# A CIN kernel with gathered embeddings: field rows sorted by pair of four dims, turned, and stored as one wheel per pair

## What was changed

The rows of a tile are sorted by pair on ScalarE (`rows_t`) before TensorE turns them, so that a turned block holds 32 fields x 4 dims of one pair. Each pair has its own wheel in DRAM with rows of 2 KB side by side, each block of 32 shifted by 4 fields more. `xb` holds shifts 1 to 4 and 17 to 20 instead of 0 to 7. Layer 1 has four full tiles of products (shifts 1 to 16 in all) and a fifth of 32 partitions with the squares, which ScalarE makes. Pair 0 of tile 0 is stored ahead of the others, from two queues. From tile 2 on a tile is turned at step 4*tile, its copy to `lines` stands first in ScalarE's step, and it is stored at the head of SyncE's step 4*tile; tile 1 is still turned at step 5, but behind group 2. Layer 1 stands in front of group 2 up to step 6 instead of 5.

```diff
-EIGHTS = 4
-STORES = EIGHTS + 1
-WHEEL = P128 + FIELDS // EIGHTS
+BLOCKS, TURN = 4, 4
+SHIFT = [1, 2, 3, 4, 17, 18, 19, 20]
+WHEEL = P128 + SHIFT[-1]
+PIECES = ([(FIELDS * b, TURN * b, FIELDS - TURN * b) for b in range(BLOCKS)]
+          + [(FIELDS * (b + 1) - TURN * b, 0, TURN * b) for b in range(1, BLOCKS)] + [(P128, 0, SHIFT[-1])])
+STORES = len(PIECES)
...
-        wheel = nc.dram_tensor("wheel", (2, WHEEL, ROW), F32, kind="Internal").ap()
+        wheel = nc.dram_tensor("wheel", (2, PPT, WHEEL, COLS), F32, kind="Internal").ap()
...
-        def turn_at(p, g):
-
-            if p == PPT + 1:
-                return 1 if g == 1 else None
-            tile = (p + 2) // PPT
-            return tile if g == 2 and (p + 2) % PPT == 0 and 2 <= tile < TILES else None
+        def turn_in(p):
+
+            return 1 if p == PPT + 1 else p // PPT if p % PPT == 0 and 2 <= p // PPT < TILES else None
+
+        def store_piece(eng, slot, j0, j1, piece):
+
+            row, field, count = piece
+            dst = wheel[slot, j0, row:, :]
+            dst = bass.AP(dst.tensor, dst.offset, [[P128, DPP * count], [WHEEL * COLS, j1 - j0], [1, P128]])
+            return eng.dma_start(dst, lines[DPP * field:DPP * (field + count), j0:j1, :])
...
-                    src = bass.AP(src.tensor, src.offset, [[ROW, P128], [ROW, GROUP], [1, COLS]])
...
+                src = bass.AP(src.tensor, src.offset, [[COLS, P128], [COLS, GROUP], [1, COLS]])
...
-                if t == PPT:
-                    store_lines(1)
-                if in_range(t):
-                    if j == 0:
-                        wait_stored(tile)
-                    if t < SLOTS:
-                        load_xb(t)
-                    if t > 0:
-                        load_x4(t)
-                    if t >= SLOTS:
-                        load_xb(t)
-                if turn_at(t, 2):
-                    store_lines(turn_at(t, 2))
+                if tile > 0 and tile < TILES and j == 0:
+                    store_lines(tile)
+                    wait_stored(tile)
+                if t == 1:
+                    wait_stored(0)
+                if 0 < t < PAIRS:
+                    if t >= SLOTS:
+                        load_x4(t)
+                    load_xb(t, 0)
+                    if t < DVE_PAIRS:
+                        load_x4(t)
+                    load_xb(t, 1)
+                    if DVE_PAIRS <= t < SLOTS:
+                        load_x4(t)
...
-            store_lines(0)
+            sp.wait_ge(lines_ready, 1)
+            for piece in PIECES[0:STORES:2]:
+                store_piece(sp, 0, 0, 1, piece).then_inc(first_stored, 16)
+            sp.wait_ge(first_stored, 16 * STORES)
+            for part in range(2):
+                load_xb(0, part)
+            store_lines(0, 1)
...
-                    pool.wait_ge(top_loaded[s], loads)
-                    pool.tensor_tensor(z1[:, slot, L1_FULL, :], x4[:, slot, :], xb[:, s, L1_FULL, :], ALU.mult)\
-                        .then_inc(z1_ready, 1)
...
+            def sort_rows(tile):
+
+                wait_gathered(act, tile)
+                wait(act, tile_turned, tile)
+                nc.scalar.activation(rows_t[:, :, :].rearrange("p j (m d) -> p j m d", d=DPP),
+                                     rows[:, tile % 2, :, :].rearrange("p m (j d) -> p j m d", d=DPP),
+                                     ACT.Copy).then_inc(rows_sorted, 1)
...
+            def squares(t):
+
+                wait_x4(act, t)
+                wait(act, l1_done, t - 1)
+                nc.scalar.activation(z1[0:FIELDS, t % 2, L1_FULL, :], x4[0:FIELDS, t % 2, :], ACT.Square)\
+                    .then_inc(squares_ready, 1)
...
+                if turn_in(p):
+                    copy_lines(turn_in(p))
                 if in_range(t1):
                     relu(0, tile + (j - 2) // PPT, (j - 2) % PPT, l1_done, t1 + 1, acc1, True)
...
-                for g in (1, 2):
-                    if turn_at(p, g):
-                        copy_lines(turn_at(p, g), 0)
-                        copy_lines(turn_at(p, g), 1)
+                if in_range(p - 1):
+                    squares(p - 1)
+                if turn_in(p + 1):
+                    sort_rows(turn_in(p + 1))
...
-                    if isinstance(tile, int) and p < PPT + 2:
+                    if p < PPT + 3:
 
                         if g == 2:
                             layer1(p - 2, j % 2)
...
-                    if turn_at(p, g):
-                        turn(turn_at(p, g))
+                    if turn_in(p) and g == (2 if p == PPT + 1 else 1):
+                        turn(turn_in(p))
```

More of the change, by code:

```diff
@@ L53 @@
 SLOTS = 5
-EIGHTS = 4
-STORES = EIGHTS + 1
-WHEEL = P128 + FIELDS // EIGHTS
-ROW = DIM * P128
+BLOCKS, TURN = 4, 4
[4 more added lines that the diff above has]
+STORES = len(PIECES)
 GATHER_LEAD = 2
@@ L118, in build_program @@
         rows4 = sb("rows4", [P128, DPP, 4, FIELDS])
-        lines = sb("lines", [P128, 2 * EIGHTS - 1, P128])
+        rows_t = sb("rows_t", [P128, PPT, P128])
+        lines = sb("lines", [P128, PPT, P128])
         ident = sb("ident", [P128, P128])
@@ L132, in build_program @@
         w0_sb = sb("w0_sb", [P128, L1_TILES, HID])
-        w0b_sb = sb("w0b_sb", [P128, L1_FULL - 1, HID])
+        w0b_sb = sb("w0b_sb", [P128, L1_FULL, HID])
         w1_sb = sb("w1_sb", [P128, 2 * MT, HID])
@@ L162, in build_program @@
         held_no, part_no = xb[:, 1, 0, 0:kinds[-1][0]], xb[:, 1, 1, 0:1]
-        rot0_rows = z[:, 1, :, :, :].rearrange("p s g n -> p (s g n)")[:, 0:DPP * WHEEL]\
+        rot0_rows = z[:, 1, :, :, :].rearrange("p s g n -> p (s g n)")[:, 0:DPP * (P128 + TURN)]\
             .rearrange("p (d w) -> p d w", d=DPP)
@@ L180, in build_program @@
         candidates = [xk[0][:, 0, :], xk[0][:, 1, :], xk[1][:, 0, :], xk[1][:, 1, :]]
-        rot0_ps = [xk[0][:, 0, :], xk[0][:, 1, :], xk[1][:, 0, :], xk[1][:, 1, :], acc[0][:, :]]
+        rot0_ps = [xk[0][:, 0, :], xk[0][:, 1, :], xk[1][:, 0, :], xk[1][:, 1, :]]
         x0_ps = acc[1][:, :]
@@ L208, in build_program @@
         rows_spread = sem("rows_spread")
+        rows_sorted = sem("rows_sorted")
         tile_turned = sem("tile_turned")
+        first_stored = sem("first_pair_stored")
         lines_ready = sem("lines_ready")
@@ L220, in build_program @@
         z1_ready = sem("z1_ready")
+        squares_ready = sem("squares_ready")
         l1_done = sem("l1_done")
@@ L306, in _, with load_xb, store_lines @@
                 sp.dma_start(dst, src).then_inc(tower_loaded, 16)
-            def load_xb(t):
+            def load_xb(t, part):
                 s = t % SLOTS
-                for v0, loaded, product in ((0, low_loaded[s], GROUPS - 1), (GROUP, top_loaded[s], GROUPS)):
-                    if t >= SLOTS:
-                        sp.wait_ge(z_ready[1], GROUPS * (t - SLOTS) + product)
-                    src = wheel[t // PPT % 2, v0:, COLS * (t % PPT):]
-                    src = bass.AP(src.tensor, src.offset, [[ROW, P128], [ROW, GROUP], [1, COLS]])
-                    sp.dma_start(xb[:, s, v0:v0 + GROUP, :], src).then_inc(loaded, 16)
+                v0, loaded, product = ((0, low_loaded[s], GROUPS - 1), (GROUP, top_loaded[s], GROUPS))[part]
+                if t >= SLOTS:
+                    sp.wait_ge(z_ready[1], GROUPS * (t - SLOTS) + product)
+                src = wheel[t // PPT % 2, t % PPT, SHIFT[v0]:, :]
+                src = bass.AP(src.tensor, src.offset, [[COLS, P128], [COLS, GROUP], [1, COLS]])
+                sp.dma_start(xb[:, s, v0:v0 + GROUP, :], src).then_inc(loaded, 16)
             def load_x4(t):
-                wait(sp, z1_ready, 2 * (t - 2) + 2)
-                src = wheel[t // PPT % 2, 0:FIELDS, COLS * (t % PPT):COLS * (t % PPT + 1)]
+                wait(sp, z1_ready, t - 1)
+                wait(sp, squares_ready, t - 1)
                 for q in range(4):
-                    sp.dma_start(x4[QUAD * q:QUAD * (q + 1), t % 2, :], src).then_inc(x4_loaded[t % 2], 16)
-            def store_lines(tile):
-                slot = tile % 2
+                    sp.dma_start(x4[QUAD * q:QUAD * (q + 1), t % 2, :], wheel[t // PPT % 2, t % PPT, 0:FIELDS, :])\
+                        .then_inc(x4_loaded[t % 2], 16)
+            def store_lines(tile, first_pair=0):
                 if tile >= 2:
@@ L335, in store_lines @@
                         wait_x4(sp, t)
[L336 to L343, removed]
+                sp.wait_ge(lines_ready, tile + 1)
+                for piece in PIECES:
+                    store_piece(sp, tile % 2, first_pair, PPT, piece).then_inc(wheel_stored[tile % 2], 16)
             def wait_stored(tile):
@@ L382, in gather @@
                 pool.wait_ge(ids_loaded[c], 16 * tile)
-                wait(pool, tile_turned, tile - 1)
+                wait(pool, rows_sorted, tile - 1)
                 pool.sem_inc(gather_let_go, 1)
@@ L433, in step @@
                     if t == DVE_PAIRS:
```

(81 more changed lines are left out.)

## What the kernel has to compute

```python
def _L0_rec_ref(embeddings, W0, W1, W2):
    x0 = embeddings                                   # (1024, 32, 16)
    xk = x0
    outs = []
    for W in (W0, W1, W2):                            # W0 (32,32,64), W1 and W2 (32,64,64)
        xk = jax.nn.relu(jnp.einsum('bmd,bhd,mhk->bkd', x0, xk, W))
        outs.append(jnp.sum(xk, axis=2))
    return jnp.concatenate(outs, axis=1)              # (1024, 192)
e = jnp.stack([tbl_0[ids[:, 0]], ..., tbl_31[ids[:, 31]]], axis=1)
z = _L0_rec_ref(e, L0_rec_W0, L0_rec_W1, L0_rec_W2)
h = jnp.concatenate([z.reshape(z.shape[0], -1), dense_ctx], axis=1)
h = jnp.maximum(h @ W_top1 + b_top1, 0.0)
h = jnp.maximum(h @ W_top2 + b_top2, 0.0)
y = h @ W_top3
```

## The kernel as it stood

| what | before |
| --- | --- |
| time, median of 3 | 697.78 us |
| time of the profiled execution | 697.86 us |
| its span in the trace | 696.1 us |
| TensorE busy (matmul) | 601.4 us, 86% |
| VectorE busy | 589.9 us, 85% |
| GpSimd busy | 476.9 us, 69% |
| ScalarE busy | 309.2 us, 44% |
| mean granted TensorE clock | 0.963 |
| DMA packets, MB, mean rate | 71595, 92.21 MB, 132 GB/s |

### Its profile

One profiled execution on the slowest core, in us unless ns is written; L12 is line 12 of the kernel. 1 busy time (PEld: TensorE's weight loads), 2 busy tenths in 40 slices (PEclk: granted clock), 3 DMA queues, 4 the chain that ended last, 5 costly groups with the idle time before them and its releaser, 6 DMA issues.

```text
span 696.1 us, 8529 instructions
## 1 busy us (share of the span) xinstructions
PE 601.4 (86%) x3134; PEld 268.2 (39%) x3134; DVE 589.9 (85%) x292; ACT 309.2 (44%) x547; POOL 476.9 (69%) x383
## 2 busy tenths in 40 slices
PE   7835970699999989898989899998999999999998
PEld 7723530243333333333433333333333333333443
DVE  5526990299999999999999999999999999999930
ACT  0302450055555555555555544554455555555412
POOL 7777850888888888888888888888894545420220
PEclk9976995699999999999999999999999999999999
DMA  9599218587677766786668766866676655400000
GB/s 295 130 224 244 45 33 194 134 194 152 139 141 173 172 140 140 164 170 126 131 147 172 142 136 135 188 135 127 137 186 134 137 134 136 112 1 0 1 1 0
DMA packets 71595, 92.21 MB, mean 132 GB/s; under 512 B 12241, under 2 KB 33697, under 8 KB 71426
## 3 DMA queue, kind: packets, MB, share of 16 engines
q1 hardware_dynamic: 63970, 89.71, 55.5%
q0 software_dynamic: 7584, 1.96, 3.8%
HBM read 82.72 MB, written 8.92 MB: 132 GB/s over the span
## 4 chain that ended last, share of the span: by engine, by line
POOL 38%; issue 24%; DVE 20%; PE 11%; DMA 3%; ACT 1%; SPq 1%; POOLq 0%; DVEq 0%; ACTq 0%
POOL rows L387 22%; DVE z L637 20%; POOL zacc L402 5%; POOL z L442 5%; PE acc_l L768 4%; POOL z L446 3%; DMA x<-wheel 2%; PE acc_l L753 2%; POOL rows L424 2%; PE acc_l L779 2%; DMA rows<-tbl,ids_sb 1%; PE xk L734 1%; POOL zacc L406 1%; SPq L324 1%; ACT xk L497 1%
## 5 line engine op out<-in xcount | busy, mean ns | idle before, releaser
L637 DVE TENSOR_TENSOR z<-xb,xk 128x2048 f32<-128x2048 f32 x256 | 564.5, 2279 | 60.4 <-PE acc_l L768 42.0
L768 PE MATMUL acc_l<-z,w_sb 128*64 128x512 f32 x1920 | 438.2, 598 | 22.8 <-DVE z L637 22.7
L387 POOL DMA_INDIRECT rows<-tbl,ids_sb x224 | 216.3, 966 | 65.0 <-issue 64.0
L768 PEld LDWEIGHTS acc_l<-z,w_sb 128*64 128x64 f32 x1920 | 151.7, 137 | 261.6 <-issue 259.8
L442 POOL TENSOR_TENSOR z<-x,xb 128x2048 f32<-128x2048 f32 x29 | 132.1, 4555 | 61.1 <-DMA xb<-wheel 37.7
L479 ACT ACTIVATE r<-acc_l 64x256 f32<-64x256 f32 x72 | 27.3, 379 | 313.5 <-PE acc_l L753 272.8
L497 ACT ACTIVATE xk<-r 32x512 f32<-32x512 f32 x256 | 151.6, 592 | 15.2 <-DVE z L637 11.5
L753 PE MATMUL acc_l<-z,w_sb 128*64 128x256 f32 x640 | 90.1, 392 | 49.0 <-issue 28.8
L753 PEld LDWEIGHTS acc_l<-z,w_sb 128*64 128x64 f32 x640 | 54.0, 141 | 105.4 <-issue 76.9
L493 ACT ACTIVATE xk<-r 64x512 f32<-64x512 f32 x128 | 76.3, 596 | 6.1 <-DVE z L637 3.6
L402 POOL TENSOR_TENSOR zacc<-zacc,r 128x512 f32<-128x512 f32 (+1 forms) x32 | 41.0, 1280 | 45.9 <-ACT r L483 30.8
(11 more groups left out here) (65 smaller groups left out, 130.1 us busy)
## 6 DMA issues: line engine op xcount, KB each, us to landing
xb<-wheel SPq DMA_DIRECT2D x64, 1024.0 KB, 8.6
wheel<-lines SPq DMA_DIRECT2D x32, 256.0 KB
x<-wheel SPq DMA_DIRECT2D x124, 64.0 KB
rows<-tbl,ids_sb POOLq DMA_INDIRECT x237
xb<-pack SPq DMA_DIRECT2D x1, 1152.0 KB, 10.0
w_sb<-w_cin SPq DMA_DIRECT2D x2, 512.0 KB, 8.3
ids_wide<-ids_picked SPq DMA_DIRECT2D x1, 640.0 KB, 5.2
xb<-pack SPq DMA_DIRECT2D x1, 640.0 KB, 7.5
```

The costliest lines, as they stand in the source:

```text
L387: pool.indirect_dma_start(out=rows[:, tile % 2, n, :], out_offset=None, in_=tables[n], in_offset=bass.IndirectOffsetOnAxis(ap=ids_sb[:, n: ...
L637: nc.vector.tensor_tensor(z[:, n, g % 2, :, :], xb[:, s, v0:v0 + GROUP, :], xk[n][:, u, :].unsqueeze(1).broadcast_to([P128, GROUP, COLS]), ...
L768: last = nc.tensor.matmul(acc[bank][HID * n:HID * (n + 1), :], weights[n][:, k, :], z[:, n, g % 2, v, :], start=k == 0, stop=k == 2 * MT - 1)
```

## Measured

Run time went down by 3.4%.

| what | before | after |
| --- | --- | --- |
| time, median | 697.13 us (4 runs) | 672.91 us (4 runs: 671.75 to 675.45) |
| ratio | | 0.9657, 95% interval 0.9626 to 0.9688 |
| profiled execution | 697.86 us | 675.45 us |
| its span | 696.1 us | 673.6 us |
| VectorE busy | 589.9 us | 588.0 us |

What follows compares the result with a forecast made beforehand. VectorE was taken to bound the steady part, leaving at most a few microseconds there; the arrival of tile 1 was to give -23 us (pair 4 opening near 121.5 us, before near 144.6 us), so 674 us, range 660 to 692.

Steps and rivals of the forecast that it cites:

- VectorE bounds the even part, so GpSimd's product cannot shorten it: From 200 to 600 us: VectorE busy 390.98 of 400.00 us, so dropping GpSimd's small product gains at most a few microseconds.
- Copy near 93.5 us, product of pair 4 near 111.5 us: Arrival of batch tile 1: turned tile copied by 93.5 us against 102.2 us, 8.7 us sooner; GpSimd's product starts near 111.5 us.
- Faster refill from longer contiguous pieces: Tile 1, first wheel load to GpSimd's product: 12 us instead of 15.8 us, with four times longer contiguous pieces.
- Pair 4 opens at 121.5 us: After GpSimd's product ends near 116 us, layer 1, relu and spread add some 5.5 us before VectorE opens pair 4.
- Four products in the hole, worth 8.88 us: Layer 1 of pair 4 behind the second group lets VectorE make four products before pair 4 opens, saving 8.88 us.
- Late stores as the way to slower: Tiles 2 to 7, stored in their first load's step: six waits of 8 us cost 48 us, giving 723 us; slower 0.10.
- The earlier start of pair 0 adds little: At the kernel's start: pair 0 starting earlier gains little, since layer 1 of pair 3 waits for GpSimd's stream of gathers.

## Afterwards

### Why the prediction was right in its sum, and where its steps were wrong

The forecast was 674 us and the median is 672.91 us, but that is luck in good part, as the sum came out of two errors that cancel. It put 23 us into the start (all up to VectorE's first product of step 8, where tile 1 has arrived) and at most a few microseconds into the even part behind it; the traces show 13.6 us and 8.9 us.

**Main cause of the outcome.** Tile 1 reaches the engines sooner, and GpSimd no longer paces VectorE.

In the start, take the stretch from GpSimd's product of pair 3 to step 8. It took 78.3 us before (83.89 to 162.2 us) and 64.4 us after (84.19 to 148.55 us), 13.9 us less. From the end of layer 1 of pair 3 to the end of the copy it is 7.4 us less (9.1 us before, 1.7 us after), because the copy no longer waits for ScalarE's spreads. The refill, from the first wheel load to GpSimd's product of pair 4, shrank by 6.7 us (15.8 us before, 9.1 us after). The stores between the two grew by 2.4 us, and what comes behind that product shrank by 2.3 us. The runs that undid one part each bear out the first two: with the copy put back behind the spreads alone, the kernel took 679.8 us, 6.9 us more; with the loads taken from rows 8 KB apart instead of side by side, the refill was 5.2 us longer and the kernel took 675.9 us, 3.0 us more. What shortened the refill by the other 1.5 us was not tried. With the place of layer 1 alone put back the kernel took 1.8 us more, with intervals that overlap. The prices of single parts do not add up to the whole, since each part shifts the wait that the next one meets.

In the even part, GpSimd lost a product of 1.27 us a pair. With that product alone left out of the kernel before, it took 686.0 us instead of 696.7 us, and VectorE's small waits, 9.0 us in all, were gone. By its trace 9.8 us of that kernel's gain lay in the even part, and the stretch of the start above shrank by 1.1 us.

**"VectorE bounds the even part, so GpSimd's product cannot shorten it": wrong.** This is the step that failed. 390.98 of 400.00 us busy was read as full. The 9.0 us that were missing were all real time, since VectorE's idle time is time lost where VectorE is the bound. The engine that made it wait was one that the page shows 69% busy (79% from 200 to 600 us): GpSimd's step of 18.2 us on average was longer than VectorE's 17.6 us for as long as it also gathered rows, and both kinds of small wait went when its small product was left out of the kernel before (its step is then 17.0 us).

**Copy near 93.5 us, product of pair 4 near 111.5 us: right in sum.** The copy ended at 95.2 us and the product began at 111.58 us. Three errors cancel. Layer 1 of pair 3 was to end 1.3 us sooner for want of the small product, at 91.8 us, and ended at 93.5 us. That reason was wrong: in the kernel before TensorE was busy up to layer 1 and did not wait for that product, and with the product alone left out, layer 1 began 6.8 us behind the start of GpSimd's product of pair 3, as before. In the kernel after it began 2.0 us sooner, but took 4.73 us and not 2.4 us. The stores, forecast at 5 to 6 us from the copy to the first load, took 7.3 us. The refill took 9.1 us and not the 12 us that were estimated.

**Faster refill from longer contiguous pieces: right direction, wrong cause.** With the loads cut into landing pieces of 2 KB, they took 5.2 us instead of 5.1 us and the kernel 673.6 us. What made them slow again was the distance of the rows in DRAM: 7.9 us for a load from rows 8 KB apart, against 8.6 us before.

**Pair 4 opens at 121.5 us: 8 us too early.** It opened at 129.45 us. Between product and relu the forecast had only layer 1. GpSimd's list puts eight gathers between the product and the sum over dims that frees the relu's buffer. Before, the same sum came at 138.56 us and layer 1 ended later still, so no row named it. With those gathers issued a step sooner the kernel took 669.6 us and pair 4 opened at 125.57 us. There VectorE waits for TensorE, which took 4.73 us for layer 1 at a granted clock of 0.50, where the same 20 matmuls took 2.52 us at 1.00 for pair 3 with the loads from rows 8 KB apart. That the lower clock is all of the last 4.1 us was not shown.

**Four products in the hole, worth 8.88 us: wrong.** With layer 1 of pair 4 put back ahead of the first group the kernel took 674.7 us, 1.8 us more. Moved behind the hole, to 121.40 us, the four products still fit beside GpSimd's gathers and its sum, which ended at 125.6 us.

**Late stores as the way to slower: did not come.** VectorE runs from 148.55 us through 212 products (466.99 us) with no wait, and 216 of them even with the loads taken from rows 8 KB apart.

**The earlier start of pair 0 adds little: right.** Pair 1's products in layer 1 came at 46.70 us instead of 56.19 us, and VectorE then stood idle for 14.99 us: GpSimd, behind its gathers, began the product of pair 3 at 84.19 us, where it had been 83.89 us before.

### What to carry to other kernels

An engine that is 98% busy is not full: ask what the 2% wait for, and add up the step of each engine that feeds it, because one whose step is 0.6 us longer paces the whole pipeline while its share of the span says 69%. When a hole closes, walk the next chain through every list in order, also through engines that do unrelated work ahead of a small thing that others wait for (here a sum behind eight gathers). Where a transfer got faster, undo packet size and distance in memory one at a time before one of them is given the credit. Before two traces are compared, look how far apart they are already where the code is still the same: here it was up to 1.9 us.

### What the runs showed of the hardware that was not expected

- Loads of 1 MB from DRAM in rows of 2 KB, each row read by up to four partitions: side by side they landed in 5.1 to 5.2 us whether they were cut into 2 KB or 8 KB, and 8 KB apart in 7.9 us. In the refill the DMA engines moved 310 and 247 GB/s at 0.98 and 0.97 busy. The mechanism was not tried. The Trainium skill, "DMA: Bandwidth & Descriptors", section "Latency and other measured facts", has DMA rates falling with the distance of rows in HBM at large powers of two (from 512 KiB up), and advises a padded pitch or a contiguous layout. Those are copies between HBM tensors at far larger pitches than the 8 KB of these loads, so the trace agrees in direction only; a padded pitch was not tried.
- Arriving early at a wait cost time. In the kernel after, TensorE idled for 9.23 us ahead of layer 1 of pair 3; the granted clock was 0.50 from 88 to 96 us, which is 1.2 of 2.4 GHz, and each of the 20 matmuls took 631 ns instead of the 380 ns of before at a granted clock of 1.00. With the loads taken from rows 8 KB apart, which made the first pairs later, the idle time was 1.78 us, the clock stayed at 1.00, and the 20 matmuls took 2.52 us instead of 4.73 us. In the other four kernels made from the one after, the idle time was 5.50 to 7.97 us and the 20 matmuls took 3.95 to 4.73 us. The Trainium skill, "TensorE: Matmul & The Clock Gate", section "What's actually happening", says that the throttled clock is the default and that activity releases it; the two levels in this trace agree.
